# Both batches' 64 rows of the third cross attention in one unit of 128 rows

### Which function is being tuned?

```python
def _L2_xattn_ref(query, key, Wq, Wk, Wv):      # query 16x64x128, key 16x1601x128
    Q = jnp.einsum('bsd,ed->bse', query, Wq)
    K = jnp.einsum('bsd,ed->bse', key, Wk)
    V = jnp.einsum('bsd,ed->bse', key, Wv)
    alpha = jnp.einsum('bqd,bkd->bqk', Q, K)
    alpha = jax.nn.softmax(alpha, axis=2)
    return jnp.einsum('bqk,bkd->bqd', alpha, V)
...
x = x + _L2_xattn_ref(_layernorm(x, axis=-1), ctx_1024, L2_xattn_Wq, L2_xattn_Wk, L2_xattn_Wv)
```

### Which lines change?

`attend` takes `parts` in place of `rows` and `queries`: for each unit a list of a slice of rows, the queries that go there, and the batch. `score` writes each part's scores to its slice of partitions, `weigh` multiplies each part's columns of the transposed weights with its own batch's values, and all between them acts on 128 rows. `cross2` has one unit of two parts of 64 rows; `cross3` has the same 16 units as before, with one part each. The diff:

```diff
--- before.py
+++ after.py
@@ -210,7 +210,8 @@
             c.passed(1)
 
 
-def attend(nc, M, *, units, rows, queries, keys, values, bufs, pt, consume, bias=None, keep=None, scale=1.0):
+def attend(nc, M, *, units, parts, keys, values, bufs, pt, consume, bias=None, keep=None, scale=1.0):
+
 
     tiles = CTX_TILES
     chunks = [list(range(4 * c, 4 * c + 4)) for c in range(3)] + [[12]]
@@ -222,11 +223,11 @@
     banks = [M.psA, M.psB, M.psC]
 
     def buf(u):
-        return bufs[u % 2][0:rows, 0:S]
+        return bufs[u % 2][:, 0:S]
 
     def col(kind, u):
         i = 16 * kind + u % 4
-        return M.small[0:rows, i:i + 1]
+        return M.small[:, i:i + 1]
 
     with nc.Block(no_gpsimd_drain=True) as block:
         @block.tensor
@@ -234,9 +235,10 @@
             def score(u):
                 if u >= 1:
                     pe.wait_ge(used.sem, used.at(u))
-                for a in range(0, S, 512):
-                    m = min(512, S - a)
-                    mm = pe.matmul(M.psS[0:rows, a:a + m], queries(u), keys(u, a, m), start=True, stop=True)
+                for r, queries, b in parts(u):
+                    for a in range(0, S, 512):
+                        m = min(512, S - a)
+                        mm = pe.matmul(M.psS[r, a:a + m], queries, keys(b, a, m), start=True, stop=True)
                 mm.then_inc(scores.sem, 1)
 
             def turn(u):
@@ -247,19 +249,21 @@
                         pe.wait_ge(moved.sem, moved.at(g - 2))
                     for i, j in enumerate(js):
                         a, m = tiles[j]
-                        mm = pe.transpose(banks[g % 3][0:m, i * P:i * P + rows], buf(u)[:, a:a + m],
-                                          M.w("ident")[0:rows, 0:rows])
+                        mm = pe.transpose(banks[g % 3][0:m, i * P:(i + 1) * P], buf(u)[:, a:a + m], M.w("ident"))
                     mm.then_inc(turned.sem, 1)
 
             def weigh(u):
                 if u >= 1:
                     pe.wait_ge(consumed.sem, consumed.at(u))
-                for c, js in enumerate(chunks):
-                    pe.wait_ge(moved.sem, moved.at(u * NC + c + 1))
-                    for j in js:
-                        m = tiles[j][1]
-                        mm = pe.matmul(M.psD[:, 0:rows], values(u, j), pt[0:m, j * P:j * P + rows],
-                                       start=(j == 0), stop=(j == len(tiles) - 1))
+                of = parts(u)
+                for n, (r, _, b) in enumerate(of):
+                    for c, js in enumerate(chunks):
+                        if n == 0:
+                            pe.wait_ge(moved.sem, moved.at(u * NC + c + 1))
+                        for j in js:
+                            m = tiles[j][1]
+                            mm = pe.matmul(M.psD[:, r], values(b, j), pt[0:m, j * P + r.start:j * P + r.stop],
+                                           start=(j == 0), stop=(j == len(tiles) - 1))
                 mm.then_inc(weighed.sem, 1)
 
             for u in range(units + 2):
@@ -284,9 +288,8 @@
                     act.wait_ge(turned.sem, turned.at(g + 1))
                     if u >= 1 and c == 0:
                         act.wait_ge(weighed.sem, weighed.at(u))
-                    src = banks[g % 3][0:m, 0:len(js) * P].rearrange("p (j r) -> p j r", r=P)[:, :, 0:rows]
-                    dst = pt[0:m, js[0] * P:(js[-1] + 1) * P].rearrange("p (j r) -> p j r", r=P)[:, :, 0:rows]
-                    act.activation(dst, src, ACT.Copy).then_inc(moved.sem, 1)
+                    act.activation(pt[0:m, js[0] * P:(js[-1] + 1) * P], banks[g % 3][0:m, 0:len(js) * P],
+                                   ACT.Copy).then_inc(moved.sem, 1)
 
             for u in range(units + 1):
                 if u >= 1:
@@ -302,7 +305,7 @@
                 dve.wait_ge(scores.sem, scores.at(u + 1))
                 if u >= 2:
                     dve.wait_ge(turned.sem, turned.at(NC * (u - 1)))
-                ps = M.psS[0:rows, 0:S]
+                ps = M.psS[:, 0:S]
                 if keep is not None:
                     dve.tensor_tensor(buf(u), ps, keep(u), ALU.mult).then_inc(used.sem, 1)
                     dve.wait_ge(used.sem, used.at(u + 1))
@@ -1945,11 +1948,11 @@
 
     qp, UT = M.at(A3_Q, P), M.at(A3_UT, P)
     fold_queries(nc, M, M.w("x2_qk"), 1, qp)
-    attend(nc, M, units=2, rows=T,
-           queries=lambda u: qp[:, u * T:(u + 1) * T], keys=lambda u, a, m: M.ctxT[u][:, a:a + m],
-           values=lambda u, j: M.ctxN[u][0:CTX_TILES[j][1], j, :],
+    attend(nc, M, units=1,
+           parts=lambda u: [(slice(b * T, (b + 1) * T), qp[:, b * T:(b + 1) * T], b) for b in range(2)],
+           keys=lambda b, a, m: M.ctxT[b][:, a:a + m], values=lambda b, j: M.ctxN[b][0:CTX_TILES[j][1], j, :],
            bufs=[M.at(a, 1664) for a in A3_BUF], pt=M.at(A3_PT, 1664),
-           consume=lambda dve, link, u: dve.tensor_copy(UT[:, u * T:(u + 1) * T], M.psD[:, 0:T]))
+           consume=lambda dve, link, u: dve.tensor_copy(UT, M.psD[:, 0:P]))
     project_out(nc, M, "x2", [(UT, M.w("x2_wv"))])
 
 
@@ -1981,9 +1984,8 @@
         return dve.tensor_copy(UT[:, 2 * p:2 * p + 2, b * T:(b + 1) * T],
                                M.psD[:, 0:P].rearrange("p (h t) -> p h t", t=T))
 
-    attend(nc, M, units=16, rows=P,
-           queries=lambda u: qp[:, u * P:(u + 1) * P], keys=lambda u, a, m: M.ctxT[u // 8][:, a:a + m],
-           values=lambda u, j: M.ctxN[u // 8][0:CTX_TILES[j][1], j, :],
+    attend(nc, M, units=16, parts=lambda u: [(slice(0, P), qp[:, u * P:(u + 1) * P], u // 8)],
+           keys=lambda b, a, m: M.ctxT[b][:, a:a + m], values=lambda b, j: M.ctxN[b][0:CTX_TILES[j][1], j, :],
            bufs=[M.at(a, 1664) for a in A3_BUF], pt=M.at(A3_PT, 1664), consume=keep_rows,
            bias=lambda u: gone[u // 8], keep=lambda u: keep[u // 8], scale=0.125)
     vo = M.w("x3_vo")
```

### What did one profiled run look like?

One profiled execution on the slowest core, in us unless ns is written; L12 is line 12 of the kernel. 1 busy time (PEld: TensorE's weight loads), 2 busy tenths in 40 slices (PEclk: granted clock), 3 DMA queues, 4 the chain that ended last, 5 costly groups with the idle time before them and its releaser, 6 DMA issues. The chain is left out here.

```text
span 4979.3 us, 71851 instructions
## 1 busy us (share of the span) xinstructions
PE 3767.9 (76%) x26212; PEld 2691.2 (54%) x26212; DVE 2853.1 (57%) x7197; ACT 2247.8 (45%) x4574; POOL 1108.1 (22%) x741
## 2 busy tenths in 40 slices
PE   4777967779668796687966779667796677876878
PEld 3445744457445674455744557445674456644666
DVE  3753666536665367643676436764367644685446
ACT  3552445524555245542455424644346443474433
POOL 1350023400234003330033300433004320043200
PEclk9887978979888797897978979789798897987988
DMA  6301032010420104100051100411004010040100
GB/s 195 57 1 68 4 60 53 1 68 4 67 46 22 51 1 72 40 35 38 2 75 37 60 13 23 58 33 68 4 28 56 29 68 4 28 56 29 68 4 28
DMA packets 67176, 205.97 MB, mean 41 GB/s; under 512 B 8538, under 2 KB 44652, under 8 KB 63340
## 3 DMA queue, kind: packets, MB, share of 16 engines
q1 hardware_dynamic: 66796, 200.97, 17.5%
HBM read 147.95 MB, written 0.52 MB: 30 GB/s over the span
## 5 line engine op out<-in xcount | busy, mean ns | idle before, releaser
L196 POOL TENSOR_TENSOR stat<-stat,weights 128x1 f32<-128x1 f32 x96 | 53.0, 552 | 2597.4 <-DVE stat L187 2449.7
L687 DVE TENSOR_SCALAR_CACHE_REDUCE arena<-scores_banks 128x1024 f32<-128x1024 f32 (+1 forms) x512 | 486.5, 988 | 48.5 <-PE scores_banks L498 48.1
L239 PE MATMUL scores_banks<-ctx_cols,arena 128*128 128x512 f32 (+2 forms) x1152 | 471.4, 557 | 54.6 <-PEq L1909 23.5
L655 POOL TENSOR_TENSOR arena<-arena 128x1601 f32<-128x1601 f32 x120 | 431.9, 3599 | 330.1 <-DVE arena L700 330.1
L598 ACT ACTIVATE arena<-arena,small 128x1601 f32<-128x1601 f32 x256 | 417.9, 1632 | 141.9 <-DVE small L690 138.3
L261 PE MATMUL bank_d<-arena,ctx_rows 128*128 128x128 f32 (+3 forms) x3744 | 468.0, 284 | 4.3 <-DVE arena L1981 4.3
L1621 POOL TENSOR_TENSOR row_numbers<-row_numbers,weights 128x8 f32<-128x8 f32 (+1 forms) x224 | 368.1, 1646 | 388.0 <-DVE row_numbers L1666 386.6
L261 PEld LDWEIGHTS bank_d<-arena,ctx_rows 128*128 128x128 f32 (+1 forms) x3744 | 447.9, 199 | 7.0 <-DVE arena L1981 5.8
L239 PEld LDWEIGHTS scores_banks<-ctx_cols,arena 128*128 128x128 f32 (+1 forms) x1152 | 214.8, 197 | 309.5 <-issue 274.5
L498 PE MATMUL scores_banks<-arena,weights 128*128 128x512 bf16 (+1 forms) x1024 | 267.1, 354 | 107.6 <-DVE arena L687 72.5
L277 ACT ACTIVATE arena<-arena,small 128x1601 f32<-128x1601 f32 (+1 forms) x144 | 235.5, 1636 | 141.0 <-DVE small L313 140.5
(11 more groups left out here) (406 smaller groups left out, 8245.2 us busy)
## 6 DMA issues: line engine op xcount, KB each, us to landing
weights<-in_weights SPq DMA_DIRECT2D x16, 4096.0 KB, 12.2
arena<-weights SPq DMA_DIRECT2D x256, 150.1 KB, 4.1
arena<-in_experts SPq DMA_DIRECT2D x8, 3072.0 KB, 10.4
ctx_cols<-in_ctxT SPq DMA_DIRECT2D x18, 800.5 KB
ctx_rows<-in_ctx SPq DMA_DIRECT2D x18, 768.0 KB
arena<-weights SPq DMA_DIRECT2D x128, 100.1 KB, 4.6
weights<-in_weights SPq DMA_DIRECT2D x1, 11791.0 KB, 43.2
arena<-in_folds SPq DMA_DIRECT2D x1, 5248.0 KB, 15.7
```

The costliest lines, as they stand in the source:

```text
L239: mm = pe.matmul(M.psS[0:rows, a:a + m], queries(u), keys(u, a, m), start=True, stop=True)
L655: pool.tensor_tensor(buf(u, 0), buf(u, 0), buf(u, 1), ALU.add).then_inc(weights.sem, 1)
L687: dve.tensor_scalar(buf(u, s)[:, a:e], M.psS[:, a:e], 1.0, None, ALU.mult, ALU.max, accum_out=max_col(u, s, p)).then_inc(used.sem, 1)
```

### How long did it take before?

| | before |
|---|---|
| measured time, median of 3 | 4982.14 us |
| the profiled execution's own time | 4980.93 us |
| its span | 4979.3 us |
| mean granted TensorE clock | 0.867 of full speed |
| PE busy | 3767.9 us (76%) |
| PE weight loads busy | 2691.2 us (54%) |
| DVE busy | 2853.1 us (57%) |
| ACT busy | 2247.8 us (45%) |
| POOL busy | 1108.1 us (22%) |

### What was predicted before the run?

TensorE's chain at clock 0.50 in the third cross attention was taken to decide: 456.9 + 2.9 + 11.6 = 471.4, 5.3 us later, taken as 5 us for each of 8 turns; predicted 5022 us, range 4988 to 5034 us.

### What happened to the run time?

New time over old: 1.0018, so close to no change.

The kernel takes 4992.55 us with the change (median of 20 runs, 4986.79 to 4996.54) and 4983.29 us without it (20 runs): ratio 1.0018, interval 1.0012 to 1.0025. It is 9.3 us slower; 5 us for each of the 8 turns, 40 us in all, had been forecast.

The account below looks back on a forecast made before the run.

Parts of the forecast that it names:

- The direction: Sign of the whole kernel's change: slower by over 0.2%, given a chance of 0.85.
- a case that had been given a chance of 0.10: Whole kernel: time with the change within 0.2% of the time before, chance 0.10.
- The chain's first links: Third cross attention, first turn: 443.35 + 5.57 + 2.90 + 5.08 gives 456.9 for the first transposition.
- The overlap of two units: Third cross attention before: TensorE worked on one unit while VectorE and ScalarE had the other; the change takes this away.
- the turn and both weighings at 0.50: Third cross attention: transpositions (2.9 us) and value matmuls (11.6 us) all at half clock, ending at 471.4, 5.3 us later.
- a term too large by 5.4 us: Third cross attention: the 26 value matmuls, 11.6 us at half clock, against 6.24 us at the full one.
- the old second weighing: Third cross attention before: second unit's value matmuls, 5.81 us, at 0.50 throughout though PE was fully busy.
- The other way that had been named: Third cross attention: full clock through pause, transpositions and value matmuls, ending at 464.6, 1.5 us earlier; kernel 4970 us; faster by over 0.2%: 0.05.
- has the same work: Fourth cross attention (`cross3`): work the same as before the change; no size given.

### Why was the prediction wrong?

**The main cause.** The kernel became 9.3 us slower because of a stage that the change does not touch. The last self-attention went from 28.9 to about 32.6 us in each of the 8 turns, +29.6 us. In that stage TensorE runs through 256 short instructions in 1.4 us (the scores: 128 matmuls and their weight loads) while the DMA engines move the next pair's context at over 230 GB/s. TensorE's program comes in packets of 16 KB, and the instructions of one packet end inside that run, before the change too. The change took out 28 instructions ahead of the stage. With that the next packet started 8.4 to 8.7 us after the stage's start, where it had come at 3.6 to 4.9, and TensorE stood still for about 3.6 us, until 1.2 to 1.6 us after that packet's end. With 28 idle waits put back ahead of that stage, the changed kernel took 4964.5 us; with the same waits behind the stage, 4994.4 us. The kernel before, with 7 value matmuls left out (27 instructions net), took 5012.1 us, against 4984.8 for the whole one in the same runs. With the transfers of the next pair started behind the run of scores, the changed kernel took 4965.5 us: both the shift of the program and the busy DMA engines are needed. The Trainium skill ("Runtime: NRT & Kernel Launch", section "Instruction fetch mechanics") says that programs are fetched in blocks of 16 KiB, 256 instructions, through a DMA queue of their own; the packets here agree. It also says that the cost of crossing such a block is mostly hidden; here it was not, with 3.6 us a turn.

**The direction was forecast, for a reason that did not happen.** The forecast was 40 us more, all of it in the third cross attention itself. That stage became 2.05 us shorter a turn, 16.4 us in all. That the time lies inside the stated range (4988 to 5034 us) is luck, and the small loss, 0.18%, is a case that had been given a chance of 0.10. Without the pause elsewhere the change is a gain: 4964.5 against 4984.8 us.

**The chain's first links were sized well.** The forecast put both batches' scores one behind the other, then one passage through maximum, exponential and division, then the transpositions. Forecast 8.5 us for both scores, measured 7.50 in the first turn; 5.08 us from the maximum to the first transposition, measured 5.12 (452.34 to 457.46); 2.9 us for the transpositions at half clock, measured 2.83 (457.46 to 460.29). The overlap of two units was indeed lost.

**The step that failed in the stage: "I expect the turn and both weighings at 0.50".** The transpositions ran at a granted clock of 0.51, but both weighings at the full one, 2.4 GHz (0.96 over the first turn's, 1.00 in later turns), and took 6.18 us, not 11.6: a term too large by 5.4 us. The argument had been that a fully busy TensorE had not brought the clock back in the old second weighing. That is true of the value matmuls, and was taken over for a stretch that begins with something else: 13 transpositions of 128 columns without a gap, for 2.8 us. With the 28 idle waits in front and all 13 transpositions the kernel took 4964.5 us. With 9 of the 13 left out (and waits in their place) the clock stayed at 0.50, the weighing took 11.20 us, and the kernel 4992.0 us. So the clock came back behind the full run of transpositions and not behind the short one. The other way that had been named, all of it at the full clock and the stage 1.5 us shorter, came close to the stage's time but not for its reason: the transpositions did run at half clock, and the scores took 1.0 us less than forecast. The Trainium skill ("TensorE: Matmul & The Clock Gate", section "What's actually happening") says that the gate follows how busy the engine has recently been; the trace agrees with the fall to 0.50 after the 5.1 us without a matmul, and not with a plain reading of busy, as the records call the 11.1 us at 0.50 busy throughout.

**The step that was missing.** Of the rest of the kernel the forecast said only that `cross3`, the fourth cross attention, has the same work. The stages behind the change moved by more than the stage itself. The self-attention and the experts directly behind it took 10.0 us more in the 8 turns. In both kernels the granted clock, at 0.50 before that, rises 32.8 to 33.5 us after the start of the third cross attention; as that stage is shorter now, the self-attention begins earlier against this rise, and more of its first matmuls run at half clock. In the first turn, before and after:

```profile
472.50 1.43 PE L822 MATMUL bank_a<-x_normed_T,weights 128*128 128x128 f32 x8 [0.37 <-ACT x_normed_T L206]
472.68 2.01 PE L825 MATMUL bank_a<-x_normed_T,weights 128*128 128x128 f32 x8 [0.37 <-ACT x_normed_T L206]
```

`cross3` gained 14.6 us, about 3.0 us in each of five of the eight turns, in which its projections and first scores now had more of the full clock (in the second turn the projections took 5.47 us in place of 6.66). That gain also came with the old two units and 27 fewer instructions, so it does not belong to the single unit; what sets the clock's phase there was not tried. Together with +3.5 us in the other stages these nearly cancel (-1.1 us), and what is left is -16.4 and +29.6.

### What carries over to other kernels?

Removing instructions from one engine's program moves all that follows in its packets of 16 KB, and a dense run of very short instructions next to a large transfer can then wait for its own program (here 3.6 us in each turn): in a trace this is idle time with the releaser "issue" in the middle of a row of equal instructions. When an edit changes the time in a stage that it does not touch, put as many idle instructions back as it took out, in front and then behind, before any other theory; or start the transfer behind the dense run, which does not depend on the count. A stage's clock is read from the work that directly precedes each piece, not from how busy a similar piece was elsewhere: the value matmuls here ran at 1.00 behind the transpositions, and at 0.50 in the old second weighing.

### What did the runs show of the hardware that was not expected?

A shift of 27 or 28 instructions in a program of some 7000 is worth 3.6 us a turn, 0.6% of this kernel, with no work added. The packet that came 8.4 to 8.7 us after the stage's start under 235 to 342 GB/s of other transfers came at 5.1 to 5.2 us without them. Wherever TensorE ran dry, it went on 1.2 to 1.6 us after the end of the packet.

Value matmuls of 64 columns behind 128x128 weight loads kept PE busy for 11.1 us (10.9 us of weight loads) at a granted clock of 0.50, while behind 2.8 us of transpositions of 128 columns without a gap it stood at 1.00.
